# A graph layer pair on one core: tile columns in node order, rows written in runs of eight words, and the mask added by DMA

**Trace summary.** One profiled execution on the slowest core, in us unless ns is written; L12 is line 12 of the kernel. 1 busy time (PEld: TensorE's weight loads), 2 busy tenths in 40 slices (PEclk: granted clock), 3 DMA queues, 4 the chain that ended last, 5 costly groups with the idle time before them and its releaser, 6 DMA issues.

```text
span 574.8 us, 8226 instructions
## 1 busy us (share of the span) xinstructions
PE 410.0 (71%) x3170; PEld 398.5 (69%) x3170; DVE 361.6 (63%) x749; ACT 269.5 (47%) x522; POOL 199.4 (35%) x237
## 2 busy tenths in 40 slices
PE   3989997946995799955896699838987750028480
PEld 3989987946895699955896599838986750028470
DVE  3586633423964697445954777446945949498973
ACT  4411251032436954344427944335529942346954
POOL 0003400020963242033954251018935440443363
PEclk9999998978997899977996989959997895559695
DMA  8454101024043003026032002034042042412001
GB/s 309 167 187 135 38 11 73 2 73 156 11 10 101 20 1 111 1 74 192 10 31 89 11 1 111 5 89 174 11 70 61 1 110 37 110 37 74 1 19 55
DMA packets 40267, 39.95 MB, mean 70 GB/s; under 512 B 26914, under 2 KB 32420, under 8 KB 39716
## 3 DMA queue, kind: packets, MB, share of 16 engines
q1 hardware_dynamic: 33620, 30.19, 17.9%
q10 hardware_dynamic: 5328, 5.05, 4.9%
q0 software_dynamic: 1280, 4.20, 2.0%
HBM read 30.94 MB, written 4.29 MB: 61 GB/s over the span
## 4 chain that ended last, share of the span: by engine, by line
DMA 43%; DVE 25%; PE 14%; ACT 9%; issue 6%; POOL 2%; SPq 1%; ACTq 0%; POOLq 0%; DVEq 0%
DMA ab_row<-ab_col 15%; DMA d_row<-haug 13%; DVE rows_ab L752 10%; PE hop_ps L605 7%; DVE ring L772 5%; DMA rows_ab<-ab_row 5%; DMA ring<-d_row 4%; DMA xres<-xn 3%; ACT ring L395 3%; DMA xn<-in_x 3%; DVE ring L779 3%; ACT xn L372 2%; PE misc_ps L559 1%; PE pv_ps L605 1%; PE pv_ps L621 1%
## 5 line engine op out<-in xcount | busy, mean ns | idle before, releaser
L621 PE MATMUL pv_ps<-haug,ring 128*128 128x129 f32 x1024 | 129.5, 285 | 68.0 <-DVE ring L779 59.3
L621 PEld LDWEIGHTS pv_ps<-haug,ring 128*128 128x128 f32 x1024 | 124.2, 200 | 71.4 <-DVE ring L779 62.2
L772 DVE SCALAR_TENSOR_TENSOR ring<-rows_ab,haug,ring 128x1024 f32<-128x1024 f32 x64 | 87.0, 1366 | 83.5 <-DMA rows_ab<-ab_row 70.9
L322 POOL TENSOR_TENSOR ring<-ring,neg_t 128x1024 f32<-128x1024 f32 x24 | 66.0, 2749 | 185.4 <-DVE ring L772 185.2
L605 PE MATMUL hop_ps<-z_hi,a_hi 128*128 128x256 f32 x256 | 82.7, 323 | 54.8 <-DVE xn L732 29.5
L752 DVE CUSTOM_DVE_ANT_0 rows_ab<-neg,ring 128x1024 f32<-128x1024 bf16 x64 | 85.2, 1332 | 46.6 <-DMA ring<-d_row 45.3
L395 ACT ACTIVATE ring<-rows_ab,d 128x1024 f32<-128x1024 f32 x64 | 73.4, 1160 | 71.6 <-DMA rows_ab<-ab_row 67.7
L403 ACT ACTIVATE ring<-ring 128x1024 f32<-128x1024 f32 x64 | 68.4, 1070 | 68.9 <-POOL ring L322 36.0
L605 PEld LDWEIGHTS hop_ps<-z_hi,a_hi 128*128 128x128 f32 x256 | 56.4, 221 | 57.1 <-DVE xn L732 30.7
L605 PE MATMUL hop_ps<-z_lo,a_hi 128*128 128x256 f32 x256 | 79.5, 310 | 0.0
L605 PE MATMUL hop_ps<-z_hi,a_lo 128*128 128x256 f32 x256 | 78.8, 308 | 0.0
(11 more groups left out here) (83 smaller groups left out, 623.0 us busy)
## 6 DMA issues: line engine op xcount, KB each, us to landing
rows_ab<-ab_row SPq DMA_DIRECT2D x16, 512.0 KB, 4.9
xt_sb<-in_xt ACTq DMA_DIRECT2D x36, 128.0 KB, 2.3
ring<-in_adj SPq DMA_DIRECT2D x8, 512.0 KB, 9.0
xn<-in_x SPq DMA_DIRECT2D x4, 1024.0 KB, 5.3
ring<-in_adjt SPq DMA_DIRECT2D x8, 512.0 KB, 4.8
ring<-d_row SPq DMA_DIRECT2D x8, 512.0 KB, 5.1
xres<-xn SPq DMA_DIRECT2D x8, 512.0 KB, 5.9
out<-rows_ab POOLq DMA_DIRECT2D x16, 256.0 KB, 2.9
```

Of the source, the lines that this page charges most:

```text
L322: nc.gpsimd.tensor_tensor(ring[:, s % RING, :], ring[:, s % RING, :], neg_t[:, nth(s % K), :], ALU.add).then_inc(zm_done.sem, 1)
L621: mm = nc.tensor.matmul(pv_ps[:, bank, at * PVW:(at + 1) * PVW], ring[:, s % RING, i * P:(i + 1) * P], haug[:, b, k, 0:PVW], start=(k == 0 ...
L772: v.scalar_tensor_tensor(tile, rows_ab[:, b, 0], haug[:, b, k, F + 2:F + 3], tile, ALU.add, ALU.max).then_inc(z_done.sem, 1)
```

**Starting point.**

| what | value |
|---|---|
| median of 3 runs | 583.14 us (579.82 to 584.55) |
| profiled execution: time, span | 576.57 us, 574.8 us |
| busy: TensorE, VectorE, ScalarE, GpSimd | 410.0, 361.6, 269.5, 199.4 us |
| share of the chain that ended last: DMA, VectorE, TensorE, ScalarE, GpSimd | 43%, 25%, 14%, 9%, 2% |
| of it `ab_row<-ab_col`, `d_row<-haug` | 15%, 13% |
| ScalarE's Exp (L403) waiting for GpSimd's mask (L322) | 36.0 us |
| TensorE's products with the tiles (L621) and their weight loads, x1024 each | 129.5 us and 124.2 us busy |

**Computes.**

```python
h = x @ W                                  # [N, 128]
e = leaky_relu((h @ a_src)[:, None] + (h @ a_dst)[None, :], 0.2)
e = where(adj + eye == 0, -1e9, e)
attn = softmax(e, axis=-1)
x = layernorm(x + elu(attn @ h))
```

**Change tried.** The columns of every tile are put in node order (p, k) where they were in the order of blocks (k, p). A node's eight blocks are then neighbours in the two rows in HBM, which are written in runs of eight words where they were written word by word. `d` is first copied by VectorE into a tile of its own, and its DMA waits for VectorE's signal. The masks are written in node order once, in the first pass, with a step of eight elements, and the weights of `pv` are read with a step of eight words. GpSimd's 24 mask additions become 24 DMAs of GpSimd's queue that add the bf16 mask onto the f32 tile in SBUF.

```diff
+def in_node_order(columns):
+    return columns.rearrange("p (q k) -> p k q", k=K)
+def by_blocks(columns):
+    return columns.rearrange("p (k q) -> p k q", k=K)
...
+        d_col = sb("d_col", [P, PAIR, K])
...
-        d_row = nc.dram_tensor("d_row", [PAIR, K, P], F32, kind="Internal").ap()
-        ab_row = nc.dram_tensor("ab_row", [PAIR, 2, K, P], F32, kind="Internal").ap()
+        d_row = nc.dram_tensor("d_row", [PAIR, P, K], F32, kind="Internal").ap()
+        ab_row = nc.dram_tensor("ab_row", [PAIR, 2, P, K], F32, kind="Internal").ap()
...
             def d_to_dram(u, b):
-                sp.wait_ge(h_ev.sem, h_ev.level(u, (b + 1) * K // 2 - 1))
-                    sp.dma_start(d_row[b].rearrange("k p -> p k"), haug[:, b, :, F + 2]).then_inc(d_out.sem, 16)
+                sp.wait_ge(d_ready.sem, d_ready.level(u, b))
+                sp.dma_start(d_row[b], d_col[:, b]).then_inc(d_out.sem, 16)
...
             def d_to_all(u, b):
-                             d_row[b].rearrange("(o k) p -> o (k p)", o=1).broadcast_to([P, N])).then_inc(d_in[b].sem, 16)
+                             d_row[b].rearrange("(o p) k -> o (p k)", o=1).broadcast_to([P, N])).then_inc(d_in[b].sem, 16)
...
             def ab_to_dram(u, b):
-                    sp.dma_start(ab_row[b].rearrange("a k p -> p a k"), ab_col[:, b]).then_inc(ab_out.sem, 16)
+                sp.dma_start(ab_row[b].rearrange("a p k -> p a k"), ab_col[:, b]).then_inc(ab_out.sem, 16)
...
             def mask_z(t, s):
                 if on_pool(s):
                     pool.wait_ge(z_done.sem, z_done.level(t, s))
-                    nc.gpsimd.tensor_tensor(ring[:, s % RING, :], ring[:, s % RING, :], neg_t[:, nth(s % K), :],
-                                            ALU.add).then_inc(zm_done.sem, 1)
+                    pool.dma_start(ring[:, s % RING, :], neg_t[:, nth(s % K), :], accum_op=ALU.add).then_inc(masked_in[nth(s)].sem, 16)
...
             def exp(t, s):
                 if on_pool(s):
-                    act.wait_ge(zm_done.sem, zm_done.level(t, nth(s)))
+                    act.wait_ge(masked_in[nth(s)].sem, masked_in[nth(s)].level(t, 0))
...
             def pv(t, s, old=True):
...
-                                          ring[:, s % RING, i * P:(i + 1) * P], haug[:, b, k, 0:PVW],
+                                          in_node_order(ring[:, s % RING, :])[:, i, :], haug[:, b, k, 0:PVW],
...
             def neg_of(k):
-                link(v.tensor_scalar(neg[:, k, :], ring[:, k, :], 0.0, MASKED, ALU.is_le, ALU.mult))
+                to = in_node_order(neg[:, k, :])
+                link(v.tensor_scalar(to, by_blocks(ring[:, k, :]), 0.0, MASKED, ALU.is_le, ALU.mult))
...
             def mask_of(k):
+                to = in_node_order(to[:, nth(k), :])
-                link(v.tensor_scalar(to[:, nth(k), :], ring[:, k, :], 0.0, *ops))
+                link(v.tensor_scalar(to, by_blocks(ring[:, k, :]), 0.0, *ops))
...
             def d_columns(t, b):
                 dve.wait_ge(h_ev.sem, h_ev.level(t, (b + 1) * K // 2 - 1))
+                v.tensor_copy(d_col[:, b, :], haug[:, b, :, F + 2])
                 v.tensor_scalar(d02[:, b, :], haug[:, b, :, F + 2], ALPHA, None, ALU.mult).then_inc(d_ready.sem, 1)
```

More of the change, by code:

```diff
@@ L166, in chebyshev_then_attention @@
         exp_done = (Signal(sem("exp_done"), on_dve, 0), Signal(sem("masked_exp_done"), STEPS - on_dve, 0))
-        zm_done, p_done = Signal(sem("zm_done"), STEPS - on_dve, 0), Signal(sem("p_done"), on_dve, 0)
+        p_done = Signal(sem("p_done"), on_dve, 0)
+        masked_in = [Signal(sem(f"masked_in{i}"), 1, 0, 16) for i in range(STEPS - on_dve)]
         rsum_done = Signal(sem("rsum_done"), PAIR, 0)
@@ L222, in d_to_dram @@
             def d_to_dram(u, b):
-                sp.wait_ge(h_ev.sem, h_ev.level(u, (b + 1) * K // 2 - 1))
-                with nc.allow_non_contiguous_dma(reason="one word of each node, into the order of the tiles' columns"):
-                    sp.dma_start(d_row[b].rearrange("k p -> p k"), haug[:, b, :, F + 2]).then_inc(d_out.sem, 16)
+                sp.wait_ge(d_ready.sem, d_ready.level(u, b))
+                sp.dma_start(d_row[b], d_col[:, b]).then_inc(d_out.sem, 16)
             def d_to_all(u, b):
@@ L245, in ab_to_all @@
                 for a, signal in ((1, b_row_in), (0, a_row_in)):
-                    sp.dma_start(rows_ab[:, b, a], ab_row[b, a].rearrange("(o k) p -> o (k p)", o=1).broadcast_to([P, N])
+                    sp.dma_start(rows_ab[:, b, a], ab_row[b, a].rearrange("(o p) k -> o (p k)", o=1).broadcast_to([P, N])
                                  ).then_inc(signal[b].sem, 16)
@@ L702, in neg_of @@
                 dve.wait_ge(a_lo_done, k + 1)
-                link(v.tensor_scalar(neg[:, k, :], ring[:, k, :], 0.0, MASKED, ALU.is_le, ALU.mult))
+                to = in_node_order(neg[:, k, :])
+                link(v.tensor_scalar(to, by_blocks(ring[:, k, :]), 0.0, MASKED, ALU.is_le, ALU.mult))
                 diag = ring[:, k, k * P:(k + 1) * P]
                 link(v.tensor_tensor(diag, diag, ident[:], ALU.add))
-                v.tensor_scalar(neg[:, k, k * P:(k + 1) * P], diag, 0.0, MASKED, ALU.is_le, ALU.mult).then_inc(neg_done, 1)
+                v.tensor_scalar(to[:, k, :], diag, 0.0, MASKED, ALU.is_le, ALU.mult).then_inc(neg_done, 1)
             def mask_of(k):
                 to, ops = (neg_t, (MASKED, ALU.is_le, ALU.mult)) if on_pool(k) else (mask_t, (None, ALU.is_gt))
+                to = in_node_order(to[:, nth(k), :])
                 dve.wait_ge(at_in[k], 16)
-                link(v.tensor_scalar(to[:, nth(k), :], ring[:, k, :], 0.0, *ops))
+                link(v.tensor_scalar(to, by_blocks(ring[:, k, :]), 0.0, *ops))
                 diag = ring[:, k, k * P:(k + 1) * P]
                 link(v.tensor_tensor(diag, diag, ident[:], ALU.add))
-                v.tensor_scalar(to[:, nth(k), k * P:(k + 1) * P], diag, 0.0, *ops).then_inc(mask_done, 1)
+                v.tensor_scalar(to[:, k, :], diag, 0.0, *ops).then_inc(mask_done, 1)
             def sub_y_lo(t, c):
```

**After the run.** The edit cost 1.1% of the run time.

The changed kernel takes 588.4 us (median, 587.55 to 590.38) against 582.88 us before; the ratio is 1.0109, with a 95% interval of 1.0069 to 1.015. It is slower by about one per cent, and the time lies inside the range forecast, but on the other side of no change.

The account below looks back on a forecast made before the run. The prediction took a chain of small DMAs, writing d and ab to HBM, to bound the kernel where the change acts; 583 - 48 (shorter DMAs) + 12 (mask DMAs) = 547 us, range 512 to 595 us.

Parts of the forecast that it names:

- the strided weights: Weights of the products with the tiles, read with a step of eight words: counted as nothing, loading beside the matmuls.
- The counter-case: Product weights load at half speed, unhidden: 124 us more, half reaching the end, 609 us; slower by over 1%: 0.25.
- The rows: Writes of d and ab to HBM in runs of eight words: 96 us less gross, 48 us at the end.
- The mask DMAs: 24 DMAs replacing GpSimd's additions before Exp: 96 us more in all, an eighth, 12 us, reaching the end.
- The strided masks: Mask writing with a step of eight elements, done once: counted as nothing.

**Why the prediction was wrong.**

**The step that failed** is "I count nothing for the strided weights, which load beside the matmuls". They don't hide: with a step of eight words a load goes from a median of 192 to 336 ns, and a matmul with its load from 117 ns (32 in 3.73 us) to 239 ns (16 in 3.82 us). The 1024 matmuls of the products take 250.4 us where they took 129.5, and TensorE is busy in 129.09 of 130 us of a pass. That is the main cause of the measured outcome: with the weights read contiguously again, and all else of the change kept (the products' rows then come out under other nodes), the kernel takes 497.9 us, a ratio to the kernel before of 0.8385 instead of 1.0109, some 90 to 100 us.

**The counter-case was the case.** The prediction named just this as the strongest way to the slower side, doubled weight loads of 124 us more with half reaching the end, and gave 609 us for it; slower by over 1% had a chance of 0.25. The doubling was right: the loads went from 124.2 to 247.3 us. The half was not. In the kernel before, where TensorE still waited for the rows, the strided weights alone cost 6.9%, about 41 us of some 110 us more busy time. In the changed kernel, where those waits are gone, they cost 17 points of the time before, 90 to 100 of 118 us. The two halves of the change meet on one engine and don't add up one by one.

**The rows were undersized.** The prediction gave the shorter DMAs of `d` and `ab` 96 us gross and let half of it, 48 us, reach the end, since TensorE works on hops during the waits. By the durations in the traces the gross was about 145 us: the eight DMAs of `ab` took 87.7 us together and now take 15.3, those of `d` 87.0 and now 14.6. And more than half reached the end: with weights and masks contiguous, so that of the change only the rows, the copy of `d` and the mask DMAs are left, the kernel takes 482.55 us against 593.06, 18.75% less or 110.5 us, and the mask DMAs have about 6 of it. The hops done during a wait were no floor: a pass of 129 us held only 102.63 us of TensorE's work, so they had room later in the same pass. With the short rows a pass takes about 100 us, and TensorE is busy for 94% of it.

**The mask DMAs had the wrong sign.** The prediction counted the 24 DMAs that add the mask in GpSimd's place as 12 us against the change: 7 us each, with their issue, against an addition of 2.75 us, and an eighth of the difference at the end. With contiguous weights they are worth about 6 us for it (503.54 us with GpSimd's additions, 497.9 us with the DMAs); in the changed kernel as it stands this was not measured. One takes GpSimd 0.9 us and lands 4.3 us after its issue, sooner than assumed. What was left out is that VectorE works faster without GpSimd's additions beside it: its maxima take 1218 ns with the DMAs, and with the additions 1221 ns where none runs and 2270 ns beside one. That this is what turned the sign is argued from the traces, not shown by a run.

**The strided masks**, counted as nothing because they are written once, cost 15 us (497.9 us with them, 482.55 us with contiguous ones): `neg` takes 2450 ns a tile instead of 684, in a stretch where VectorE is busy for 21 of 28 us even with contiguous masks.

**That the time lies in the forecast range is luck.** The range was 512 to 595 us, and two large misses cancelled: the rows gave about 105 us and not 48, and the strided weights took 90 to 100 us and not nothing. In points of the time before, each step on top of the one ahead of it: rows, copy of `d` and mask DMAs -18.75, strided masks +2.6, strided weights +17.2, together +1.1. In another order the parts would differ, as the 6.9% of the strided weights alone show.

**What to carry to other kernels.**

When a layout is turned around to make one side contiguous, cost the reader that becomes strided, and cost it on the engine that will be the end once the gain is in: what an engine's waits hide today, they hide no longer when they are what the change removes. A weight load is part of the matmul's price; keep the step of f32 weights at two words or less (four words cost 8.0% here), or put the reordering elsewhere, which was not tried. A cost that is paid "only once" is still on the path if the engine is full at that time.

**What the hardware showed that was not expected.**

- Weight loads of 128x128 f32 take a median of 192, 196, 330 and 336 ns with a step of one, two, four and eight words; a matmul with its load takes 117, 122, 238 and 239 ns.
- VectorE writes a 128x1024 bf16 tile from f32 in 684 ns contiguously and in 2450 ns with a step of eight elements (16 bytes).
- A DMA that adds a bf16 tile onto an f32 tile of 512 KB in SBUF lands a median of 4.0 us after its issue in the changed kernel (3.9 to 7.9). The plain copy of 512 KB there has a median of 5.2 us:

```profile
ring<-neg_t POOLq DMA_DIRECT2D x24, 512.0 KB, 4.0
...
xres<-xn SPq DMA_DIRECT2D x8, 512.0 KB, 5.2
```

  In six of eight cases the copy is issued within 0.7 us of a broadcast of 512 KB and lands in 5.1 to 6.2 us; in the two that are issued 3.1 us behind one it lands in 2.9 and 3.1 us. In the kernel before all eight are issued within 0.5 us of a broadcast. So the 5.9 us there, from which the prediction priced the mask DMA, most likely held waiting too.
- Two rows of 4 KB to HBM, written in runs of 32 bytes instead of 4, land in 1.6 us instead of 10.9.
- With GpSimd's additions back and the weights contiguous, VectorE's maxima over a 128x1024 tile take 1221 ns on average where no addition runs (53 of 64) and 2270 ns beside one (11).
